# Experts' second layer waits for the result two experts back, and the last expert is finished in two halves

**Profiler page.** One profiled execution on the slowest core, in us unless ns is written; L12 is line 12 of the kernel. 1 busy time (PEld: TensorE's weight loads), 2 busy tenths in 40 slices (PEclk: granted clock), 3 DMA queues, 4 the chain that ended last, 5 costly groups with the idle time before them and its releaser, 6 DMA issues.

```text
span 1271.9 us, 23596 instructions
## 1 busy us (share of the span) xinstructions
PE 1191.4 (94%) x7522; PEld 850.6 (67%) x7522; DVE 863.9 (68%) x2158; ACT 599.8 (47%) x1419; POOL 342.6 (27%) x530
## 2 busy tenths in 40 slices
PE   5899999999999999999999999999998939999995
PEld 2556565566666666666666666666665839999994
DVE  6677777667676777677677666766666546777773
ACT  2465556555555555555555555555544023332320
POOL 3321221223232332323332322224334240211112
PEclk9899999999999999999999999999999959999998
DMA  4520212112221212222122222134425853675730
GB/s 154 205 110 26 108 70 80 37 51 71 71 75 58 74 58 75 71 74 77 62 71 67 67 68 89 62 100 159 135 105 203 299 186 125 211 254 196 246 123 19
DMA packets 100243, 139.66 MB, mean 110 GB/s; under 512 B 9916, under 2 KB 71486, under 8 KB 100032
## 3 DMA queue, kind: packets, MB, share of 16 engines
q1 hardware_dynamic: 91600, 113.55, 27.1%
q10 hardware_dynamic: 4464, 16.25, 3.1%
q0 software_dynamic: 4096, 8.82, 1.8%
HBM read 94.50 MB, written 48.00 MB: 112 GB/s over the span
## 4 chain that ended last, share of the span: by engine, by line
PE 75%; issue 9%; ACT 7%; DVE 5%; POOL 1%; DMA 1%; DVEq 0%; ACTq 0%; SPq 0%; POOLq 0%
PE SC L836 18%; PE Z L858 15%; PE Z L1030 9%; PE SC L1003 7%; PE XA L902 7%; ACT E L1071 7%; PE XA L808 6%; PE XB L808 4%; PE XB L818 3%; PE XA L818 3%; PE SC L772 1%; DVE V L1367 1%; DVE nm L1379 1%; DVE SC L1379 1%; PE Z L866 1%
## 5 line engine op out<-in xcount | busy, mean ns | idle before, releaser
L1071 ACT ACTIVATE E<-SC,nm 128x512 f32<-128x512 f32 (+7 forms) x512 | 375.0, 740 | 404.7 <-DVE nm L1379 404.7
L1379 DVE CUSTOM_DVE_ANT_0 SC<-SC,mask 128x512 f32<-128x512 f32 (+7 forms) x512 | 375.8, 786 | 155.5 <-PE SC L836 155.4
L836 PE MATMUL SC<-XQ,XK 64*128 64x512 f32 (+3 forms) x2304 | 265.7, 360 | 24.7 <-ACT E L1071 22.1
L858 PE MATMUL Z<-E,vs 128*64 128x512 f32 (+3 forms) x1536 | 270.6, 494 | 0.3 <-DVE vs L1355 0.3
L836 PEld LDWEIGHTS SC<-XQ,XK 64*128 64x128 f32 x2304 | 185.2, 186 | 114.7 <-issue 86.9
L858 PEld LDWEIGHTS Z<-E,vs 128*64 128x64 f32 x1536 | 100.3, 137 | 134.9 <-issue 120.0
L1030 PE MATMUL Z<-W,hh 128*128 128x256 f32 x512 | 113.2, 379 | 2.3 <-issue 2.3
L1030 PEld LDWEIGHTS Z<-W,hh 128*128 128x128 f32 x512 | 96.0, 190 | 15.1 <-issue 2.7
L1071 ACT ACTIVATION_READ_ACCUMULATOR E<-SC,nm 128x1 f32 x512 | 101.5, 198 | 0.0
L902 PE MATMUL XA<-woT,zt 128*128 128x256 f32 x384 | 89.3, 386 | 0.0
L1162 ACT ACTIVATE hh<-SC,b1t 128x256 f32<-128x256 f32 x64 | 26.9, 471 | 121.1 <-PE SC L1003 121.1
(11 more groups left out here) (251 smaller groups left out, 1989.2 us busy)
## 6 DMA issues: line engine op xcount, KB each, us to landing
W<-in_w SPq DMA_DIRECT2D x32, 1024.0 KB, 8.2
z_s<-zs ACTq DMA_DIRECT2D x31, 512.0 KB, 2.7
zt<-z_s SPq DMA_DIRECT2D x24, 512.0 KB, 3.8
W<-in_wqk SPq DMA_DIRECT2D x33, 257.0 KB, 2.7
slots_s<-zt SPq DMA_DIRECT2D x16, 520.0 KB, 4.0
xb<-slots_s SPq DMA_DIRECT2D x16, 520.0 KB, 3.7
Wv<-in_wv SPq DMA_DIRECT2D x17, 256.0 KB, 2.6
xln<-in_x SPq DMA_DIRECT2D x24, 128.0 KB, 2.5
```

The costliest lines, as they stand in the source:

```text
L836: last = pe.matmul(SC[h][:, at:at + z - a], XK[rows, ap, kp, lo:lo + P], XQ[rows, ap, qp, a:z], start=(t == 0), stop=(t == 2))
L858: last = pe.matmul(Z[DH * h:DH * h + DH, a:z], vs[:, kb, DH * h:DH * h + DH], E[:, h, EOFF[kb] + a - lo:EOFF[kb] + z - lo], start=(kb == 0 ...
L1071: act.activation(E[:, h, EOFF[kb]:EOFF[kb + 1]], SC[h][:, at:at + S - lo], ACT.Exp, bias=nm[:, h, kb:kb + 1], scale=-1.0, accum_out=rs[:, ...
L1379: dve.tensor_tensor_reduce(SC[h][:, at:at + S - lo], SC[h][:, at:at + S - lo], mask[:, 0:S - lo], 1.0, BIG, ALU.add, ALU.min, nm[:, h, kb: ...
```

**Old kernel.**

| what | value |
|---|---|
| time, median of 3 (lowest to highest) | 1274.26 us (1273.39 to 1275.14) |
| span of the profiled execution | 1271.9 us |
| TensorE busy, whole span | 94% |
| VectorE / ScalarE / GpSimd busy | 68% / 47% / 27% |
| TensorE busy, 1060 to 1250 us (experts) | 100%, granted clock 1.00 |
| granted clock, 1045 to 1060 us (first expert's start) | 0.82 |
| landing of a scatter into the output, from issue | 2.4 us (median) |

**Computes.**

```python
buf = jnp.zeros((n_exp, cap, d)).at[idx, safe_pos].add(jnp.where(keep[:, None], xf, 0.0))
h = jax.nn.relu(jnp.einsum('ecd,edh->ech', buf, W1) + b1[:, None, :])   # 16 experts, 256 rows, 256 -> 1024
y = jnp.einsum('ech,ehd->ecd', h, W2) + b2[:, None, :]                  # 1024 -> 256
out = y[idx, safe_pos] * gate[:, None]
out = jnp.where(keep[:, None], out, 0.0)
...
x = x + gb * out
```

**Change tried.** Three things differ. TensorE's second layer of expert e waits for the result of expert e-2 (none for the first two). For the last expert (`ends(e)`), the two halves go into two different PSUM banks, and `y_mm` is raised after each. VectorE forms `grow * b2 + residual` for the last expert ahead of its second layer, and then for each half does one multiply and one add and raises `y_done`; GpSimd waits for each half's `y_done` before its scatter.

```diff
+def ends(e):
+    return isinstance(e, int) and e == NE - 1
...
+        last_yps = [Z[:, HALF:HALF + D], XA[:, 0:D]]
...
                 pe.wait_ge(we_in[k], 48 * (j + 1))
-                pe.wait_ge(y_done, e + ONE)
+                if not isinstance(e, int) or e > 1:
+                    pe.wait_ge(y_done, e - 1 + ONE)
                 for m in range(4):
                     pe.wait_ge(hid_done[m], e + 1)
                 for i in range(2):
+                    bank = yps[k % 2][:, i * D:(i + 1) * D]
+                    if ends(e):
+                        bank = last_yps[i]
                     for m in range(NM):
-                        last = pe.matmul(yps[k % 2][:, i * D:(i + 1) * D], hh[:, k % 2, m, i * P:(i + 1) * P], W2[:, k, m, :],
+                        last = pe.matmul(bank, hh[:, k % 2, m, i * P:(i + 1) * P], W2[:, k, m, :],
                                          start=(m == 0), stop=(m == NM - 1))
+                    if ends(e) and i == 0:
+                        last.then_inc(y_mm, 1)
                 last.then_inc(y_mm, 1)
...
+                rows = yb[:, k % 2, :, :]
+                if ends(e):
+                    dve.wait_ge(out_done[k % 2], 32 * (NW // 2 * j + k // 2))
+                    dve.wait_ge(fin, FIN * e + 2 * B)
+                    dve.tensor_tensor(rows, grow[:, :, :], b2B[:, k, :].unsqueeze(1).broadcast_to([P, 2, D]), ALU.mult).then_inc(fin, 1)
+                    dve.wait_ge(fin, FIN * e + 2 * B + 1)
+                    dve.tensor_tensor(rows, rows, xb[:, k, :, D:2 * D], ALU.add).then_inc(fin, 1)
+                    for i in range(2):
+                        dve.wait_ge(y_mm, e + 1 + i + ONE)
+                        dve.tensor_tensor(grow[:, i, :], last_yps[i], grow[:, i, :], ALU.mult).then_inc(fin, 1)
+                        dve.wait_ge(fin, FIN * e + 2 * B + 3 + i)
+                        dve.tensor_tensor(rows[:, i, :], rows[:, i, :], grow[:, i, :], ALU.add).then_inc(y_done, 1)
+                    return
                 dve.wait_ge(y_mm, e + 1 + ONE)
...
                 for i in range(2):
+                    if ends(e) and i == 1:
+                        pool.wait_ge(y_done, e + 2 + ONE)
+                        settle(pool, pool_passed)
                     pool.indirect_dma_start(out_rows, bass.IndirectOffsetOnAxis(tok[:, k % 2, i:i + 1], 0), yb[:, k % 2, i, :], None,
                                             bounds_check=NT * P - 1, oob_is_err=False).then_inc(out_done[k % 2], 16)
```

More of the change, by code:

```diff
@@ L1685, in expert @@
                     dve.wait_ge(out_done[k % 2], 32 * (NW // 2 * j + k // 2))
-                rows = yb[:, k % 2, :, :]
                 dve.tensor_tensor(rows, Z[:, (k % 2) * HALF:(k % 2 + 1) * HALF].rearrange("p (i d) -> p i d", i=2),
```

**Forecast.** The prediction took TensorE to bound the kernel where the change acts. The last scatter would end at 1260.45 instead of 1264.71 us with the tail unchanged, so 4.2 us off 1274.3 gave 1270.1 us, range 1268.9 to 1271.9.

**After the run.** Run time stayed within half a per cent, down by 0.35%.

The changed kernel takes 1269.81 us (median of 5 runs, 1268.53 to 1270.41) against 1274.26 us (median of 5 runs, 1273.0 to 1275.14): ratio 0.9965, 95% interval [0.9954, 0.9976]. That is 4.45 us by the medians, and 3.1 to 5.9 us by the interval.

The account below looks back on a forecast made before the run.

Parts of the forecast that it names:

- The looser wait pays once, and not in the loop: Ahead of the last expert's second layer on TensorE: the 2.28 us wait goes, saving about 2.3 us once.
- The last matmuls end 7.17 us after expert 14's: End of the last second layer on TensorE: at about 1257.15 us instead of 1259.42.
- the upper bound of the gain: Whole kernel: a gain of about 4.8 us if VectorE never lagged.
- VectorE, not TensorE, then sets the pace: Last expert's ending: gate rows ready at 1255.07 us, new passes to 1256.5, halves done at 1257.3 and 1258.15.
- A pass over one half takes 0.4 us: VectorE's multiply and add for each half of the last expert: estimated 0.4 us a pass, from 0.69 over both.
- GpSimd's rate sets the second scatter, 1.28 us behind the first: Last two scatters: begin at 1258.2 and 1259.5 us, end at 1260.45; the second half's result doesn't set the last 1.28.
- The strongest way to slower: Expert stage: another instruction layout adds a second layer at half the clock, 6.9 us, giving 1277 us; chance of slower 0.03.

**Why the prediction was right.**

The main cause of the 4.45 us: ahead of the last expert's second layer TensorE stood 2.28 us for a result it did not need, and the last expert's ending was one serial string, second layer, three passes over both halves, two scatters. The change took out the wait and split the ending. From the end of expert 14's second layer to the end of the last scatter it took 14.73 us before and 10.51 us after: 4.22 us. With the looser wait alone that distance was 12.2 us, with the split ending alone also 12.2 us: each is worth 2.5 us by itself, and 0.8 us of their sum is lost when both are there. In the split ending about 1.3 us is that VectorE has 0.9 instead of 2.2 us of passes left behind the last matmul, and 1.3 us that only one scatter is left behind the last result.

The prediction was 1270.1 us, a gain of 4.2 us. The 4.45 us between the medians and the 4.22 us in the traces differ by less than the interval of the timed gain (3.1 to 5.9 us) can tell. Point by point:

- *The looser wait pays once, and not in the loop.* Held. TensorE had no gap between experts before, and from the start of expert 2's first layer to the end of expert 14's second layer it took 182.84 us before, 182.85 us in the changed kernel, and 182.84 us with the looser wait alone. Where it stood 2.28 us ahead of the last second layer, it had no gap any more. The profile after is 0.93 us earlier at the end of expert 14, and 0.79 us of that was there before the first expert. It isn't the looser wait, since with the split ending and the old wait that end came early too (1249.08 us, against 1249.98 before and 1249.05 after). What moved it was not tested.
- *The last matmuls end 7.17 us after expert 14's.* Too late by about 0.25 us (measured: 6.90), the one term that was off: it took the last second layer's length from a row that stands behind a wait (7.16 us), and without a wait it is 6.91 us. It did not reach the end, because VectorE came later, as forecast, so the 4.2 us did not hang on it. The same term made the upper bound of the gain, 4.8 us for a VectorE that never lags, too low: with the gate passes made ahead the gain was 5.06 us.
- *VectorE, not TensorE, then sets the pace.* Held. The eight passes that make the last expert's gate rows stand behind the result of expert 14 on VectorE, started 2.1 us after expert 14's second layer in both kernels, and were followed by the new passes without idle time. The two halves of the result were predicted 7.3 and 8.2 us after expert 14's second layer and measured at 7.39 and 8.20. With the gate passes made ahead, in a buffer of their own, VectorE waited 2.57 us for TensorE instead and the end came 0.84 us earlier. So beside the split ending the looser wait was worth 1.7 us (4.22 - 2.53), where by itself it was worth 2.5.
- *A pass over one half takes 0.4 us.* It took 0.41 to 0.43, where one over both took 0.69: half the elements, 60% of the time. The Trainium skill, page VectorE: DVE Perf Modes, section The TRN2 errata — SBUF-src ops pay a fixed extra latency per instruction, gives (N + 151)/0.96 ns for an fp32 add of two tensors with N elements per partition, measured there for 512 and 2048. For 512 that is 691 ns, and for 256 an estimate by the same formula is 424 ns; this trace agrees with both (0.69 and 0.41 to 0.43 us).
- *GpSimd's rate sets the second scatter, 1.28 us behind the first.* Held: they began at 1257.31 and 1258.59 us. With the first half's scatter left out, the second started 9.06 instead of 9.54 us after expert 14's second layer, 0.87 us behind its result; the added wait for the second half cost nothing.
- *The strongest way to slower*, an expert stage disturbed by the other instruction layout, with a second layer more at half the clock: it did not come. From 1060 to 1249 us TensorE was busy all 189 us at a granted clock of 1.00. From 1245 to 1259 us, the last matmuls and the ending, the changed kernel's granted clock was 1.00; this is the row by stages (stretch, its length, busy time of each engine, granted clock, DMA share, GB/s):

```profile
1245.00:1259.00 14.00, 10.95 (x51) 9.30 (x49) 8.82 (x20) 0.00 (x0) 3.96 (x5) 1.00 0.03 10
```

**What to carry to other kernels.**

Look at the last round of a loop separately: a wait that a full round of other work covers (here 5.75 us of first layer over 2.1 us of result) stands bare in the last round, where that other work is missing. When an ending is both started earlier and split, find out which engine comes late next: here the two parts of the change were worth 2.5 us each and 4.2 together, and eight short passes that could have run in a 3.1 us gap of VectorE's just before were the difference. Anchor two traces at an event that both share; the spans here differed by 0.9 us more than the change moved. Measure a loop from trace to trace in the same way: an early end of the loop looked like a gain in it, and the loop's length was the same to 0.01 us.

**What the runs showed of the hardware.**

- A second layer of 32 matmuls behind a wait takes 7.16 us, in an unbroken stream 6.91 us (13.83 for two), at a granted clock of 1.00. Nearly all of the difference lies in the first 16 matmuls: 3.69 us, against 3.47 for the other 16.
- A scatter of 128 rows of 1 KB for the last expert occupied GpSimd for 0.97 or 0.98 us and began 0.86 to 0.87 us after the result that it waited for; the next began 1.28 us after it even when its data was ready. Not every scatter was that short: with the gate passes made ahead, the first for expert 14 took 1.31 us, and the next began 1.62 us after it.
